# Attention kernel: keys held in the order (j a) instead of (a j) between the key rotation and the probability transposes

**Profile.** One profiled execution on the slowest core, in us unless ns is written; L12 is line 12 of the kernel. 1 busy time (PEld: TensorE's weight loads), 2 busy tenths in 40 slices (PEclk: granted clock), 3 DMA queues, 4 the chain that ended last, 5 costly groups with the idle time before them and its releaser, 6 DMA issues.

```text
span 646.5 us, 10947 instructions
## 1 busy us (share of the span) xinstructions
PE 633.5 (98%) x3105; PEld 526.6 (81%) x3105; DVE 513.4 (79%) x1235; ACT 318.2 (49%) x891; POOL 451.3 (70%) x374
## 2 busy tenths in 40 slices
PE   8999999998999999899999989999999999999997
PEld 7888888777888888788888878888888888888886
DVE  3987665897988898789888878889887998985442
ACT  4336622554555455454555455555554557555210
POOL 6447866998888888788888878888887668502000
PEclk9999999999999999999999999999999999999999
DMA  9997985253544544345444444535333404100002
GB/s 297 326 311 222 311 293 160 111 159 125 176 149 137 158 134 144 131 137 187 133 144 145 148 131 144 159 121 175 132 109 112 145 11 115 35 0 2 1 31 100
DMA packets 101727, 93.09 MB, mean 144 GB/s; under 512 B 8240, under 2 KB 78384, under 8 KB 101680
## 3 DMA queue, kind: packets, MB, share of 16 engines
q1 hardware_dynamic: 100256, 91.52, 44.8%
q0 software_dynamic: 384, 1.05, 0.4%
q10 hardware_dynamic: 1040, 0.00, 0.1%
HBM read 60.30 MB, written 32.24 MB: 143 GB/s over the span
## 4 chain that ended last, share of the span: by engine, by line
PE 92%; DVE 4%; issue 2%; DMA 1%; ACT 1%; DVEq 0%; SPq 0%
PE f_bank L603 12%; PE f_bank L604 12%; PE f_bank L605 12%; PE o_bank L603 10%; PE o_bank L605 10%; PE o_bank L604 10%; PE s_banks L726 6%; PE pv_bank L603 3%; PE pv_bank L605 3%; PE pv_bank L604 3%; PE s_banks L727 2%; PE t_bank L605 1%; PE t_bank L603 1%; PE s_banks L603 1%; PE s_banks L605 1%
## 5 line engine op out<-in xcount | busy, mean ns | idle before, releaser
L1015 ACT ACTIVATE prob<-prob,small 128x128 f32<-128x128 f32 x256 | 99.8, 391 | 58.6 <-DVE small L1559 58.4
L603 PE MATMUL o_bank<-wo_hi,o_hi 128*128 128x512 f32 x248 | 98.7, 398 | 6.2 <-DVE o_lo L1420 6.1
L603 PE MATMUL f_bank<-xT_hi,wq_hi 128*128 128x512 f32 x256 | 103.0, 402 | 0.3 <-DVE t_sin L1467 0.3
L604 PE MATMUL f_bank<-xT_lo,wq_hi 128*128 128x512 f32 x256 | 100.0, 390 | 0.0
L605 PE MATMUL f_bank<-xT_hi,wq_lo 128*128 128x512 f32 x256 | 99.9, 390 | 0.0
L605 PE MATMUL o_bank<-wo_hi,o_lo 128*128 128x512 f32 x248 | 96.9, 391 | 0.0
L1292 POOL TENSOR_TENSOR prob<-prob,small 128x512 f32<-128x512 f32 x64 | 66.7, 1042 | 43.2 <-DVE small L1569 43.0
L604 PE MATMUL o_bank<-wo_lo,o_hi 128*128 128x512 f32 x248 | 96.8, 390 | 0.0
L1283 POOL TENSOR_TENSOR q<-t_cos,t_sin 128x512 f32<-128x512 f32 x64 | 82.8, 1294 | 19.9 <-DVE t_sin L1467 19.8
L1467 DVE TENSOR_TENSOR t_sin<-f_bank,rope 64x512 f32<-64x512 f32 x128 | 88.1, 688 | 2.7
L1250 POOL TENSOR_TENSOR q_lo<-q,q_hi 128x512 fp32r<-128x512 f32 x64 | 82.7, 1293 | 5.1 <-ACT q_hi L945 5.1
(11 more groups left out here) (173 smaller groups left out, 1470.6 us busy)
## 6 DMA issues: line engine op xcount, KB each, us to landing
p_scratch<-p_blk SPq DMA_DIRECT2D x51, 256.0 KB, 2.0
p<-p_scratch SPq DMA_DIRECT2D x51, 256.0 KB, 3.1
k_scratch<-ks_parts SPq DMA_DIRECT2D x16, 512.0 KB, 3.1
raw<-in_L_xattn_Wq_dram SPq DMA_DIRECT2D x32, 256.0 KB, 2.9
raw<-in_L_xattn_Wo_dram SPq DMA_DIRECT2D x32, 256.0 KB, 2.7
k_parts<-k_scratch SPq DMA_DIRECT2D x16, 512.0 KB, 4.9
v_scratch<-vs_hi SPq DMA_DIRECT2D x16, 256.0 KB, 4.1
v_scratch<-vs_lo SPq DMA_DIRECT2D x16, 256.0 KB, 4.2
```

The lines of the kernel that those rows point to most:

```text
L603: nc.tensor.matmul(dst, st[0], mv_[0], start=start, stop=False)
L604: nc.tensor.matmul(dst, st[0], mv_[1], start=False, stop=False)
L1015: e = nc.scalar.activation(prob[:, k, h, :], prob[:, k, h, :], ACT.Exp, bias=nmin[k][:, h:h + 1], scale=-1.0, accum_out=psum_row[k][:, h:h ...
```

**Old kernel.**

- median of three executions: 650.63 us
- profiled execution's own time: 648.3 us
- its span in the profile: 646.5 us
- TensorE matmuls busy: 633.5 us (98%)
- VectorE busy: 513.4 us (79%)
- GpSimd busy: 451.3 us (70%)
- ScalarE busy: 318.2 us (49%)
- granted TensorE clock: 0.999 of full speed

**Task.**

```python
q = (query @ Wq).reshape(nb, q_len, H, D).transpose(0, 2, 1, 3)
k = (key @ Wk).reshape(nb, q_len, KVH, D).transpose(0, 2, 1, 3)
v = (value @ Wv).reshape(nb, q_len, KVH, D).transpose(0, 2, 1, 3)
q = q * cos + _rotate_half(q) * sin
k = k * cos + _rotate_half(k) * sin
k = jnp.repeat(k, GROUPS, axis=1)
v = jnp.repeat(v, GROUPS, axis=1)
scores = jnp.einsum('bhqd,bhkd->bhqk', q, k) / jnp.sqrt(jnp.float32(D))
scores = jnp.where(mask == 0, jnp.float32(-1000000000.0), scores)
attn = jax.nn.softmax(scores, axis=-1)
x = jnp.einsum('bhqk,bhkd->bhqd', attn, v)
x = x.transpose(0, 2, 1, 3).reshape(nb, q_len, H * D)
return x @ Wo
```

**Patch.** The keys of a batch are numbered (a j), a from 0 to 31 and j from 0 to 3. After the change the rotated keys are written in the order (j a), so that the score columns come out of the matmul in that order, and the mask is held in the same order. Where VectorE transposes the probabilities it takes block j as 32 columns that lie side by side, and `p_blk` holds what it held before. Where TensorE transposes them, the mask operations read scores and mask with a step of 32 elements and write the probabilities in the old order.

```diff
+        def keys_apart(t):
+            return t.rearrange("p (b j a) -> p b a j", b=HB, j=4)
+
+        def keys_together(t):
+            return t.rearrange("p (b a j) -> p b a j", b=HB, j=4)
...
@@ -1263,7 +1271,8 @@
                 if kk >= 2:
                     pool.wait_ge(act_khi, kk - 1)
                     pool.wait_ge(pool_klo, kk - 1)
-                nc.gpsimd.tensor_tensor(k32[:, kk % 2], t_cos[:, r % 2, :], t_sin[:, r % 2, :], ALU.add).then_inc(pool_rope, 1)
+                nc.gpsimd.tensor_tensor(keys_apart(k32[:, kk % 2]), keys_together(t_cos[:, r % 2, :]), keys_together(t_sin[:, r % 2, :]),
+                                        ALU.add).then_inc(pool_rope, 1)
 
             def k_lo_split(kk):
                 pool.wait_ge(act_khi, kk + 1)
@@ -1532,7 +1541,7 @@
                         first_chunk(s)
                 if i == 14:
                     dve.wait_ge(mask_loaded, 16)
-                    nc.vector.tensor_scalar(mfill[:, :, :], mask_raw[:, :, :], 0.0, MASKED, ALU.is_equal, ALU.mult).then_inc(dve_small, 1)
+                    nc.vector.tensor_scalar(mfill[:, :, :].rearrange("p b (j a) -> p b a j", j=4), mask_raw[:, :, :].rearrange("p b (a j) -> p b a j", j=4), 0.0, MASKED, ALU.is_equal, ALU.mult).then_inc(dve_small, 1)
 
             def mask_first(gg, c, k):
 
@@ -1547,8 +1556,13 @@
                 b = (2 * c + k) % B
                 if isinstance(n, int) and n == 0:
                     dve.wait_ge(dve_small, 4)
-                nc.vector.tensor_tensor(prob[:, k], s_parts[:, :, 1, :], mfill[:, b, :].unsqueeze(1).to_broadcast([128, GH, S]),
-                                        ALU.add).then_inc(dve_masked, 1)
+                if on_pe(n):
+                    s1 = s_parts[:, :, 1, :].rearrange("p h (j a) -> p h a j", j=4)
+                    fill = mfill[:, b, :].rearrange("p (j a) -> p a j", j=4).unsqueeze(1).to_broadcast([128, GH, S // 4, 4])
+                    op = nc.vector.tensor_tensor(prob[:, k].rearrange("p h (a j) -> p h a j", j=4), s1, fill, ALU.add)
+                else:
+                    op = nc.vector.tensor_tensor(prob[:, k], s_parts[:, :, 1, :], mfill[:, b, :].unsqueeze(1).to_broadcast([128, GH, S]), ALU.add)
+                op.then_inc(dve_masked, 1)
 
             def mask_rest(gg, c, k):
 
@@ -1556,8 +1570,10 @@
                 dve.wait_ge(dve_masked, n + 1)
                 dve.sem_inc(dve_go, 1)
                 for h in range(GH):
-                    op = nc.vector.tensor_tensor_reduce(prob[:, k, h, :], s_parts[:, h, 0, :], prob[:, k, h, :], 1.0, HUGE,
-                                                        ALU.add, ALU.min, nmin[k][:, h:h + 1])
+                    s0, masked = s_parts[:, h, 0, :], prob[:, k, h, :]
+                    if on_pe(n):
+                        s0, masked = s0.rearrange("p (j a) -> p a j", j=4), masked.rearrange("p (a j) -> p a j", j=4)
+                    op = nc.vector.tensor_tensor_reduce(masked, s0, masked, 1.0, HUGE, ALU.add, ALU.min, nmin[k][:, h:h + 1])
                 op.then_inc(dve_mask, 1)
 
             def mask_scores(gg, c, k):
@@ -1577,7 +1593,7 @@
                 else:
                     dve.wait_ge(p_stored[k], 16 * swap_turn(gg, c) - 16)
                 nc.vector.transpose(p_blk[:, k, :].rearrange("p (j h b) -> p j h b", j=4, h=GH),
-                                    prob[:, k].rearrange("p h (a j) -> p j h a", j=4)).then_inc(dve_pblk, 1)
+                                    prob[:, k].rearrange("p h (j a) -> p j h a", j=4)).then_inc(dve_pblk, 1)
 
             def pT_lo_split(gg, c, k):
 
```

**Outcome.** Change in run time: +1.1%.

| | before | after |
|---|---|---|
| median of the first timing (4 executions each) | 649.8 us | 656.84 us (654.46 to 658.9) |
| ratio after to before, 95% interval | | 1.0108 [1.0059, 1.0156] |
| profiled execution's own time, span | 648.3, 646.5 us | 654.46, 652.7 us |
| VectorE busy | 513.4 us | 499.1 us |
| TensorE matmuls busy | 633.5 us | 636.4 us |

A second timing on another chip (12 executions, 23 of the kernel before) gave 654.0 us against 650.38, a ratio of 1.0056 [1.0033, 1.008]. The change makes the kernel slower in both, with intervals that lie above 1.

What follows compares the result with a forecast made beforehand. The prediction took TensorE to bound the kernel, busy for 633.5 of 646.5 us. Its sum was 650.6 - 1.8 (shorter transposes) + 1.5 (TensorE stall in the tail) = 650.3 us, range 647.3 to 654.5.

Steps and rivals of the forecast that it cites:

- TensorE bounds the loop and shorter transposes there become idle time: Middle loop: a step every 7.1 us holds about 6 us of VectorE work, so cheaper transposes mostly become idle time.
- a read with a step costs 0.41 us for 512 columns: 13 head and tail units: the first mask add, reading 128 bytes apart, costs 0.41 us more per unit.
- the four reductions might cost as much again: Same 13 units: four reductions of 287 ns each together add up to another 0.41 us per unit.
- the term of 1 to 2 us: Tail: 4.5 to 9 us more VectorE work against 5.9 us idle; TensorE has some lead, so stalls 1 to 2 us.
- The gain term: Loop start or turn: three places where VectorE is late shorten by 0.4 to 0.8 us each, 1.2 to 2.4 us.
- the range's upper end: Tail: PSUM reads at that step cost double, VectorE falls 6 us behind, TensorE runs out of work; about 654.5 us.

**Why the prediction was wrong.**

**The main cause.** 13 mask adds on VectorE outside the loop, 11 of them in the tail, read their mask in SBUF with a step of 128 bytes and take 1110 instead of 689 ns, and TensorE waits for what VectorE makes after them. With only this operand read contiguous, the full change took 650.87 us, where the full change itself took 654.0 and the kernel before 650.38 in the same timing; the ratio to the kernel before is 0.9997 [0.9973, 1.0021]. Put alone into the kernel before, the mask operations with the step took it from 650.57 to 653.95 us (ratio 1.0051 [1.0029, 1.0073]).

**That TensorE bounds the loop and shorter transposes there become idle time** was right. The transposes went from 1108 to 712 ns; 14 steps within the loop took 100.20 us before and 100.23 after, and VectorE's wait for scores grew from 4.0 to 22.1 us.

**That a read with a step costs 0.41 us for 512 columns** was taken from the transposes, and right for the add: it took 0.42 us longer. That the four reductions might cost as much again was wrong: they read PSUM with a step of 128 bytes and took 280 to 290 ns as before; an add with its scores read with the step and its mask contiguous took 680 ns. Here the step costs on the SBUF side. The Trainium skill, page "SBUF — State Buffer", section "Door 1: The DMA port swizzle", states that SBUF is read in lines of 16 bytes, that at least two accesses must fall in a line for full bandwidth, and that each crossing to a new line pays a penalty. The trace agrees for both instructions: a step of 16 bytes cost the transposes 0.40 us and a step of 128 bytes cost the adds 0.42 us, about the same. The same section says that PSUM has lines of 8 bytes and that non-contiguous access there slows matmuls; no run here times such a matmul against a contiguous one, and VectorE's PSUM reads with the step were not slowed.

**The step of the prediction that failed** was the term of 1 to 2 us (1.5 in the sum) for TensorE's stall: that TensorE, being never idle in the tail, had a lead that would take up most of the extra work. It measured 3.1 to 3.4 us in the medians, and 3.9 us between the landmarks of one execution. The 11 adds from unit 53 on bring 4.6 us (11 x 0.42), and the tail grew by 2.99 us: two thirds went through. The head's two adds bring 0.84 us and cost 0.88. A TensorE that is busy for 20.00 of 20 us showed only that it had not yet waited, not by how much VectorE could fall behind. VectorE was busy for 17.3 to 19.1 of 20 us there, and little of its idle time was spare: between the first and the last of the 11 adds its waits for other engines came to 2.6 us. The rest was mostly pauses of 0.2 us between an add and its reductions. So it could catch up only in part. After the change the chain of waits runs from a mask add through VectorE's next instructions to the low part of the transposed probabilities (`pT_lo`), which TensorE's next transposes wait for; TensorE waited for it four times, 1.2 us in all, and never before the change.

**The gain term, 1.2 to 2.4 us at three places where VectorE is late**, was too large. The entry of the loop over the middle 48 units gave 0.78 us: TensorE's wait there fell from 1.78 to 1.04 us. At the loop's two turns no gain can be read. TensorE's waits there were 1.75 and 1.70 us in the profile before and 2.34 and 2.26 us with the shorter transposes alone, but also 2.04 and 2.82 us with the long ones and the step. What sets them is VectorE, which jumps back and then sits idle before its first add, for 1.6 to 3.6 us in eight profiles. The shorter transposes alone gave a ratio of 0.9987 [0.9969, 1.0005], a gain of 1.0 us in the medians that is not clear of noise.

With the terms at their measured size the sum is 650.6 - 1.0 + 3.4 = 653.0 us. That is inside the range given (647.3 to 654.5), as is the second timing, 654.0 us, but this is no credit to the mechanism: the range's upper end stood for reads of PSUM at double cost, and these cost nothing more.

The first timing, 656.84 us, is above the range, and part of that is chance. Of its 7.0 us over the kernel before, the mask operand carries 3 to 4 us, by the later timings. None of its four executions had the full clock: two had a mean of 0.997 and took 654.5 and 655.0 us, two had 0.995 and took 658.7 and 658.9. In the second timing 5 of 12 had 1.000 and took 651.4 to 652.3 us, three had 0.997 and took 653.6 to 654.8, four had 0.995 and took 655.9 to 657.1. The four executions of the kernel before in the first timing took 648.8 to 650.7 us, the times of its executions with a mean of 0.997 or more. At 0.997 the two timings of the change nearly agree; why the first is about 2 us longer at 0.995 stays open. The kernel before loses the full clock about as often: in the two later timings 14 of its 25 and 15 of its 23 executions had 0.997 or less. At an equal clock the full change lost 3.0 to 3.7 us in the second timing.

**What to carry to other kernels.**

A layout that makes one engine's reads contiguous makes someone else's strided. Price both sides from the rows of each stretch, not from totals: 20 us saved where another engine sets the pace were worth at most 1 us here, and 5.5 us added where this engine had little slack cost over 3. When the bounding engine is 100% busy, look for the lead by the idle time of the engine that feeds it, and count only its waits for other engines; if these are short of the extra work, assume that most of its extra work goes through (two thirds in the tail here). Where an operand must be permuted, permute a PSUM operand, which cost nothing here. A second copy of the small SBUF operand in the other order should do as well for the mask; no run tried it. Before you compare medians of few executions, sort them by granted clock.

**What the runs showed of the hardware.**

- VectorE reading float32 in SBUF with a step: the transpose of 128x512 took 1108 ns with a step of 16 bytes and 712 contiguous, the add 1110 ns with 128 bytes and 689 contiguous. PSUM operands with a step of 128 bytes: the add 680 ns, the 128x128 reduction 287 ns, as when contiguous. The mask fill of 128x1024, whose write to SBUF got the step of 128 bytes while its read stayed contiguous, took 1.8 us instead of 1.2: this write with the step cost too. GpSimd's key add of 128x512, whose write to SBUF got the same step, took a median of 1306 ns instead of 1291.
- After a turn of the loop VectorE idles for 1.6 to 3.6 us before its first instruction, with nothing in the profile that it waits for. In the six profiles with the shorter transposes the two gaps averaged 2.6 us (1.99 to 3.61), in the two with the long ones 1.9 (1.56 to 2.68). The ranges overlap, and neither where the gaps come from nor whether the transposes matter is shown.
- Behind such a gap TensorE's clock can fall. After the second turn of the changed kernel TensorE had stood for 2.2 us, and then (length, busy time by engine, clock as the third value from the end):

```profile
384.00:386.00 2.00, 0.09 (x1) 0.00 (x0) 1.80 (x11) 0.72 (x4) 0.50 (x1) 1.00 0.84 237
386.00:388.00 2.00, 1.68 (x6) 1.39 (x7) 1.44 (x4) 1.56 (x7) 0.78 (x1) 0.79 0.10 29
388.00:390.00 2.00, 2.00 (x6) 1.53 (x5) 1.27 (x2) 0.00 (x0) 1.48 (x2) 0.50 0.00 0
```

  That is 1.2 instead of 2.4 GHz, a matmul every 0.43 us instead of 0.23, for eight matmuls: about 1.6 us. In the profiles the clock fell after TensorE had stood for 1.80, 2.21, 2.23, 2.26, 2.70, 2.83, 3.04 and 3.39 us at a turn, and did not after 1.70, 1.71, 1.73, 1.75, 2.04, 2.05, 2.34 and 2.82 us. The length of the standstill alone does not decide it. All six profiles with the shorter transposes had such a stretch after one turn or both and the two with the long ones had none, but the other executions do not bear this out: 14 of 25 of the kernel before had a mean clock of 0.997 or less, and beside them 5 of 10 of it with the shorter transposes alone.
